# GpSimd spreads its two key blocks of attention step 15 at the end of its step 11, instead of at the start of its step 12

**Profile.** The page is one execution under the profiler, slowest core; times in us unless marked ns, Lnnn a source line. Parts: engine busy times, 40 slices in busy tenths (PEclk is TensorE's granted clock), DMA queues, the critical chain, the costliest instruction groups (busy, mean ns, idle before and its releaser), DMA issues.

```text
span 196.2 us, 4006 instructions
## 1 busy us (share of the span) xinstructions
PE 186.4 (95%) x1254; PEld 138.6 (71%) x1254; DVE 149.0 (76%) x343; ACT 137.7 (70%) x280; POOL 111.6 (57%) x181
## 2 busy tenths in 40 slices
PE   6869989999999999998999999999999999999992
PEld 2537757778778777775776788688788888888671
DVE  2898998776667765897673779779777888887982
ACT  3546889789889887989588773975655566555471
POOL 6989986546396699937936468695622333000020
PEclk9999999999999999999999999999999999999999
DMA  4455423222243322510311103030000000000003
GB/s 110 103 142 131 121 71 80 65 74 69 70 107 96 77 72 69 123 28 3 77 43 44 41 0 80 4 80 23 0 0 0 3 0 0 0 2 0 3 0 107
DMA packets 20434, 10.40 MB, mean 53 GB/s; under 512 B 11881, under 2 KB 18542, under 8 KB 20414
## 3 DMA queue, kind: packets, MB, share of 16 engines
q1 hardware_dynamic: 19290, 9.24, 18.8%
q0 software_dynamic: 672, 0.69, 1.4%
q10 hardware_dynamic: 452, 0.23, 0.5%
HBM read 4.51 MB, written 0.52 MB: 26 GB/s over the span
## 4 chain that ended last, share of the span: by engine, by line
PE 72%; POOL 12%; DVE 6%; issue 5%; DMA 3%; ACT 1%; DVEq 0%; POOLq 0%
PE psum L1759 10%; PE psum L1422 7%; PE psum L1423 7%; PE psum L1424 7%; PE psum L1579 5%; PE psum L1523 5%; PE psum L1616 5%; PE psum L1604 5%; POOL hid_lo L739 4%; PE psum L1626 4%; PE psum L1522 3%; PE psum L1584 3%; PE psum L1754 3%; POOL ckey_rows L457 2%; PE psum L1588 2%
## 5 line engine op out<-in xcount | busy, mean ns | idle before, releaser
L984 ACT ACTIVATE gate<-psum,bias_cols 128x512 f32<-128x512 f32 (+2 forms) x35 | 23.5, 675 | 23.9 <-PE psum L1424 23.9
L844 ACT ACTIVATE probs<-psum 128x512 f32<-128x512 f32 x64 | 36.3, 596 | 3.1 <-PE psum L1584 2.0
L739 POOL TENSOR_TENSOR hid_lo<-hid,hid_hi 128x512 fp32r<-128x512 f32 x13 | 16.8, 1292 | 29.3 <-ACT hid_hi L993 29.2
L1366 DVE SCALAR_TENSOR_TENSOR gated<-psum,bias_cols,gate 128x512 f32<-128x512 f32 x32 | 23.9, 747 | 10.1 <-ACT gate L984 10.0
L1523 PE MATMUL psum<-key_blocks,query_rows 96*128 96x512 f32 x48 | 24.1, 545 | 0.0
L1378 DVE TENSOR_TENSOR hid<-gated,psum 128x512 f32<-128x512 f32 x32 | 21.9, 683 | 1.9 <-PE psum L1754 0.3
L658 POOL TENSOR_TENSOR w_late_lo<-w_ffn,w_late_hi 128x384 fp32r<-128x384 f32 x11 | 12.8, 1159 | 18.0 <-ACT w_late_hi L856 18.0
L993 ACT CAST hid_hi<-hid 128x512 fp32r<-128x512 f32 (+1 forms) x33 | 20.2, 613 | 2.5 <-DVE hid L1378 1.6
L1147 DVE TENSOR_REDUCE row_max<-psum 128x4 fp32r<-128x512 f32 x16 | 11.0, 687 | 13.9 <-PE psum L1523 13.8
L1151 DVE TENSOR_REDUCE row_max<-psum 128x4 fp32r<-128x1024 f32 x16 | 19.4, 1213 | 0.0
L1422 PE MATMUL psum<-xT_hi,w_late_hi 128*128 128x512 f32 x42 | 16.8, 399 | 0.1
(11 more groups left out here) (208 smaller groups left out, 515.1 us busy)
## 6 DMA issues: line engine op xcount, KB each, us to landing
query_rows<-queries SPq DMA_DIRECT2D x46, 64.0 KB, 2.1
key_rows<-keys SPq DMA_DIRECT2D x39, 32.0 KB, 1.9
w_ffn<-in_L_ffn_Wg SPq DMA_DIRECT2D x16, 64.0 KB, 2.0
w_ffn<-in_L_ffn_Wu SPq DMA_DIRECT2D x16, 64.0 KB, 2.2
w_ffn<-in_L_ffn_Wd SPq DMA_DIRECT2D x16, 64.0 KB, 2.1
ckey_rows<-ckeys POOLq DMA_DIRECT2D x12, 32.0 KB, 2.1
key_rows<-keys POOLq DMA_DIRECT2D x9, 32.0 KB, 2.2
x_sb<-in_x SPq DMA_DIRECT2D x2, 128.0 KB, 2.8
```

The source lines that it names most:

```text
L739: pool.tensor_tensor(hid_lo[:, n % 3, :], hid[:, n % 3, :], hid_hi[:, n % 3, :].bitcast(F32), ALU.subtract).then_inc(pool_lo_done, 1)
L844: act.activation(probs[:, i % 2, c, :], bank(B_ST + c % 2), ACT.Exp, scale=SCALE).then_inc(exp_done, 1)
L984: act.activation(gate[rows_of(n), n % 3, part], psum[of, B_GATE + n % 2, part], ACT.Silu, bias=bias_cols[of, BIAS_GATE + u:BIAS_GATE + u + ...
L1366: dve.scalar_tensor_tensor(out=gated[:, n % 3, :], in0=bank(B_UP + n % 2), scalar=bias_cols[:, BIAS_UP + u:BIAS_UP + u + 1], in1=gate[:, n ...
```

**Starting point.**

| what | value |
|---|---|
| time, median of three runs | 197.8 us |
| the profiled execution: time, span | 197.93 us, 196.2 us |
| TensorE (PE) busy, share of the span | 186.4 us, 95% |
| VectorE (DVE) busy | 149.0 us, 76% |
| ScalarE (ACT) busy | 137.7 us, 70% |
| GpSimd (POOL) busy | 111.6 us, 57% |
| granted TensorE clock, mean | 0.999 |
| chain that ended last, by engine | PE 72%, POOL 12%, DVE 6%, issue 5%, DMA 3%, ACT 1% |
| key blocks on GpSimd (line 685) | 22 instructions, 618 ns each |

**Computes.**

```python
# x (4, 256, 128), ctx_512 (4, 64, 64); H = 16 heads, D = 8
def xattn(x, ctx):
    q, k, v = (_heads(x @ W + b) for W, b in ((Wq, bq), (Wk, bk), (Wv, bv)))
    att = where(tril, einsum('bhqd,bhkd->bhqk', q, k) * scale, -inf)
    y = einsum('bhqk,bhkd->bhqd', softmax(att), v)
    qc, kc, vc = _heads(x @ Wcq + bcq), _heads(ctx @ Wck + bck), _heads(ctx @ Wcv + bcv)
    y = y + einsum('bhqk,bhkd->bhqd', softmax(einsum('bhqd,bhkd->bhqk', qc, kc) * scale), vc)
    return merge_heads(y) @ Wp + bp

def ffn(x):                                   # 1024 tokens, E = 32, I = 64, K = 8
    aff = sigmoid(x @ Wr + br)
    top_v, top_i = top_k(aff, 8)
    w_full = zeros((T, 32)).at[arange(T)[:, None], top_i].set(top_v / (sum(top_v) + 1e-9))
    shared = (silu(x @ Wg_s + bg_s) * (x @ Wu_s + bu_s)) @ Wd_s + bd_s
    gate = silu(einsum('th,ehi->eti', x, Wg) + bg)
    down = einsum('eti,eih->eth', gate * (einsum('th,ehi->eti', x, Wu) + bu), Wd) + bd
    return shared + einsum('te,eth->th', w_full, down)

x = x + xattn(layernorm(x), ctx_512)
x = x + ffn(layernorm(x))
```

**Modification.** GpSimd's `expand(i)` waits for the key rows of step `i` and for the scores of step `i - 4`, and writes key blocks 0 and 1 of step `i`. Before, GpSimd calls `expand(15)` at the start of its step 12. Now it calls it in step 11, after the layer norm's power (`tail("project", 1)`) and before the last piece of the spread table (`make_spread(3)`) and the low half of weight unit 1 (`split_unit(1)`). All other calls of `expand` stand where they stood.

```diff
             for i in range(STEPS):
 
-                if POOL_BLOCKS <= i + 3 < STEPS:
+                if POOL_BLOCKS <= i + 3 < STEPS - 1:
                     expand(i + 3)
                 pool.wait_ge(exp_done, 4 * i + 2)
...
                     add_bp(i // 2 - 1)
+                if i + 4 == STEPS - 1:
+                    expand(STEPS - 1)
                 if i < BATCH:
                     pass
                 elif i % 2 and i // 2 - 2 < SPREADS:
```

**Predicted.** TensorE was taken to set the pace, except for one 0.96 us wait on GpSimd's blocks; the y sum caps that gain at 0.66, so 197.8 - 0.65 = 197.15 us, range 196.75 to 197.6.

**After the run.** The edit hardly moved the run time (-0.38%).

The changed kernel took 197.12 us (median of five, 197.06 to 197.33) against 197.97 us of the kernel before beside it (five, 197.75 to 198.18). The ratio is 0.9962 with a 95% interval of 0.9945 to 0.9978, which is 0.75 us less of 197.97, between 0.44 and 1.09. (The ratio is not taken from the two medians, which lie 0.85 us apart.)

A forecast was written before the change was run, and what follows sets the result against it.

The forecast's parts named there:

- The 0.96 us for which TensorE stands idle ahead of the plain scores of step 15: TensorE until 93.40: the idle 0.96 us, called "issue", is a wait for GpSimd's key blocks, which end at 93.29.
- The whole idle time is gained there: 0.96 us.: Plain scores of step 15: with the blocks run from about 89.0 to 90.2, TensorE goes on at 92.44, gaining 0.96 us.
- GpSimd's last spread piece and its low half of weight unit 1: GpSimd behind the moved blocks: each ends 1.18 us later, nothing is added, and the next masking follows where it stood.
- GpSimd's second masking of step 13: GpSimd, step 13: masking can come forward by only 0.23 us; the y sum ends at about 97.24 instead of 97.47.
- TensorE turns y (transposes the y sum) at about 97.25 us: TensorE after the y sum of step 13: turn at about 97.25 us instead of 97.91, leaving 0.66 us of gain.
- From the turn of y on every engine moves together: Behind the turn of y: all engines move together, GpSimd having idle time again; about 0.65 us reaches the end.
- 198.0 us if GpSimd's shift of 1.18 us stays on the path: Downstream of the later spread piece and low half: at worst 1.18 us stays, less 0.96 gained; no chance of its own.
- 197.5 if a rate of GpSimd's own in the expert stage takes half of the gain: Expert stage: a wait set by GpSimd's own rate absorbs half the gain; called more likely than 198.0, no chance given.

**Why the prediction came out right, and where its terms were off.**

The kernel got 0.75 us faster (ratio 0.9962, 0.9945 to 0.9978, which is 0.44 to 1.09 us) where 0.65 had been forecast. The medians gave 0.85 us here and 0.63 when both kernels were run again; the traces gave 0.62, counted from one instruction that both have alike, TensorE's value product at 90.14 us before and 90.07 after, to GpSimd's last low half of the expert weights. All times "after the value product" below are counted from it. That the median came within 0.03 us of the forecast 197.15 is luck: the forecast started from 197.8, and the kernel before had 197.97 beside it. **The main cause: TensorE no longer waits for GpSimd's two key blocks of step 15.** They end at 90.16 us instead of 93.29; TensorE's plain scores of that step start 2.15 us after the value product instead of 3.26. Of these 1.11 us 0.59 are kept at the next place where TensorE needs GpSimd's work, the turn of y. With the blocks put behind the last piece of the spread table (a table for the expert weights) instead of ahead of it, they end 2.1 us later than now (2.21 us after that product against 0.09). The scores then start 0.15 us later, and the kernel took 197.10 us against 197.05: what counts is that the blocks are there when TensorE asks.

Step by step:

- *The 0.96 us for which TensorE stands idle ahead of the plain scores of step 15, called "issue" in the trace, is a wait for GpSimd's blocks.* Right. It is gone once they come early, it stays at 0.95 us when only GpSimd's work behind it is rearranged, and before the change the blocks ended 0.11 us ahead of the scores. The profile's name for an idle time is no proof that nothing ended there.
- *The whole idle time is gained there: 0.96 us.* Mis-sized: 1.11 us. The 0.96 runs from the end that the record gives the matmuls before, at 92.44. In the changed kernel those matmuls start at 91.98 and have 0.40 in the record, so to 92.38, and the scores start at 92.22, 0.16 inside. A matmul whose inputs are there starts before the recorded end of the one ahead, so an idle time counted from it is too short. The Trainium skill, Perfetto Trace Analysis, section Tensor Engine Instruction (MATMUL, LD_WEIGHTS), says that this engine's end time is computed by the profiler and not observed. The trace fits that: the recorded end lies 0.16 us behind the start of the next matmul.
- *GpSimd's last spread piece and its low half of weight unit 1, which now come 1.18 us later, cost nothing.* Right: but for the 0.07 us by which the trace stood earlier already, what follows them kept its place. GpSimd's masking of step 12 started at 93.18 us against 93.25, and ScalarE's copy of the spread table at 94.12 against 94.19.
- *GpSimd's second masking of step 13, and with it the y sum (self plus cross attention) behind it, can come forward by 0.23 us only.* The mechanism was right, the size 0.30 at the end of the y sum: the two maskings of step 13 now start 0.59 us apart, back to back, where they had been 0.87 apart. Each has 0.63 us in the record, so the second starts 0.04 inside the first, and the 0.23 was counted from a recorded end.
- *TensorE turns y (transposes the y sum) at about 97.25 us, 0.66 of gain.* The time was met to the hundredth, by luck; the gain is 0.59: from the y sum's end (97.10) to TensorE's start it takes 0.15 us, for which the forecast had 0.01, and the first 0.07 of the difference was there before the change acted. So the sum was 0.44 of slack (the y sum had been there 0.44 us before TensorE asked) + 0.30 - 0.15 = 0.59, where it had been put at 0.44 + 0.23 - 0.01 = 0.66: two small terms were off and half cancelled. The too small first term, 0.96 for 1.11, did no harm, because the later cap decides what is kept.
- *From the turn of y on every engine moves together.* Right: 0.59 us at the turn of y, 0.62 at the last low half of the weights, and in none of the six traces did the two differ by more than 0.08.
- *The ways to the other side: 198.0 us if GpSimd's shift of 1.18 us stays on the path, 197.5 if a rate of GpSimd's own in the expert stage takes half of the gain.* Neither took anything. With GpSimd's low half of weight unit 2 put behind the y sum as well, the kernel took 196.65 us against 197.05, and the trace 1.13 us less than before: the turn of y had gained 1.09 and the expert stage passed it on in full.

Where the missing 0.5 us of the 1.11 went is shown by two runs. Putting GpSimd's low half of unit 2 behind the y sum of step 13 changed nothing in the kernel before (197.64 against 197.68 us), and took another 0.40 us off the changed one (0.51 in the traces). Before the change TensorE asked for the y sum 0.44 us after it was there; after the change it waited 0.43 us for it, since a low half of 0.99 us stood ahead of the maskings that the sum follows. With that low half moved too, the wait was gone and the sum was again there 0.44 us ahead.

**What to carry to other kernels.**

When a small wait of the busiest engine is taken away, look at once for the next place where it meets the same helper engine: the slack there (here 0.44 us, plus the 0.30 by which the helper can come forward, less the 0.15 from the helper's end to TensorE's start) caps the gain, and this can be read from the trace before the change is made. A helper's work with a late consumer belongs behind its work with an early one; moving it can be worth nothing until another wait is gone, so an edit that measured "no difference" deserves a second try behind one that moved the bound. Being in time is all that counts here: blocks that are there 2.1 us ahead of need and blocks that end 0.09 us ahead of the scores differed by 0.15 us at the scores and by 0.05 in the kernel's time.

**What was not expected of the hardware.**

Only small things. Where TensorE has no gap, a group of matmuls starts inside the recorded time of the group before, between 84 and 112 us by 0.01 to 0.36 us with 0.16 as the median; at the scores it was 0.16, more than a tenth of the wait studied here. From the end of a GpSimd instruction to the start of the TensorE instruction that it releases the records show 0.09 to 0.15 us.
